# Attention starts after 8 of 17 operand blocks, and the other 9 are split inside its first unit

**Profiler page.** How to read it: one execution, slowest core, us unless ns; L and a number is a source line. 1 busy time by engine, 2 the same in 40 slices (tenths; PEclk the granted TensorE clock), 3 DMA queues, 4 the chain that set the end, 5 groups by cost and what they waited for, 6 DMA issues and landing times.

```text
span 966.4 us, 16231 instructions
## 1 busy us (share of the span) xinstructions
PE 865.3 (90%) x6195; PEld 217.3 (22%) x6195; DVE 774.1 (80%) x960; ACT 831.7 (86%) x965; POOL 83.2 (9%) x116
## 2 busy tenths in 40 slices
PE   2515999999999999999999999999999999997667
PEld 2303111111111111111111111111111111115466
DVE  4544997689658999899989998999899989963435
ACT  1742999999999999999999999999999999990134
POOL 4646000000000000000000000000000000000235
PEclk9756999999999999999999999999999999997679
DMA  6873620000005400000054000000000000004330
GB/s 198 263 231 59 156 78 1 1 2 1 2 11 61 52 1 2 1 1 2 6 64 53 1 2 1 2 1 1 2 1 2 1 1 2 1 1 124 104 105 17
DMA packets 35509, 38.91 MB, mean 40 GB/s; under 512 B 2838, under 2 KB 32057, under 8 KB 34656
## 3 DMA queue, kind: packets, MB, share of 16 engines
q1 hardware_dynamic: 34560, 36.21, 15.8%
q0 software_dynamic: 864, 1.59, 0.5%
HBM read 27.47 MB, written 10.77 MB: 40 GB/s over the span
## 4 chain that ended last, share of the span: by engine, by line
PE 69%; ACT 14%; issue 6%; DMA 4%; DVE 4%; POOL 2%; SPq 1%; ACTq 0%; POOLq 0%; DVEq 0%
PE O L659 36%; PE S L618 23%; ACT work L891 13%; PE O L618 4%; PE S L857 2%; DMA kst<-k_parts 2%; DMA k_parts<-scratch 2%; PE S L866 1%; PE O L701 1%; DVE scratch L987 1%; PE O L729 1%; POOL slot_rows L596 1%; POOL scratch L550 1%; DVE work L1137 1%; DVE rest L1114 0%
## 5 line engine op out<-in xcount | busy, mean ns | idle before, releaser
L891 ACT ACTIVATE work<-S 128x1024 f32<-128x1024 f32 x844 | 776.1, 1110 | 26.7 <-PE S L618 25.5
L659 PE MATMUL O<-work,vres 128*9 128x512 f32 x3436 | 459.1, 597 | 0.0
L618 PE MATMUL S<-qst,kst 51*128 51x512 bf16 x1672 | 308.3, 387 | 18.4 <-DMA qst<-bound_rows 2.4
L618 PEld LDWEIGHTS S<-qst,kst 51*128 51x128 bf16 x1672 | 74.3, 93 | 485.9 <-ACT work L891 481.8
L1019 DVE TENSOR_SCALAR scratch<-O 128x512 int32<-128x512 f32 x138 | 95.2, 690 | 66.8 <-PE O L618 63.4
L1041 DVE SCALAR_TENSOR_TENSOR scratch<-scratch 128x1024 f32<-128x1024 f32 x92 | 112.1, 1219 | 0.0
L1051 DVE SCALAR_TENSOR_TENSOR scratch<-scratch 128x1024 f32<-128x1024 f32 x92 | 111.8, 1216 | 0.0
L1046 DVE SCALAR_TENSOR_TENSOR scratch<-scratch 128x1024 f32<-128x1024 f32 x92 | 111.8, 1215 | 0.0
L1057 DVE SCALAR_TENSOR_TENSOR scratch<-scratch 128x1024 f32<-128x1024 f32 x69 | 84.1, 1218 | 0.0
L659 PEld LDWEIGHTS O<-work,vres 128*9 128x9 f32 x3436 | 53.8, 88 | 120.0 <-issue 91.9
L618 PE MATMUL O<-qst,kst 51*128 51x512 bf16 x184 | 69.9, 380 | 0.0
(11 more groups left out here) (156 smaller groups left out, 440.2 us busy)
## 6 DMA issues: line engine op xcount, KB each, us to landing
kst<-k_parts SPq DMA_DIRECT2D x36, 236.0 KB
work<-in_ctx_dram SPq DMA_DIRECT2D x10, 640.0 KB, 6.7
k_parts<-scratch SPq DMA_DIRECT2D x14, 384.0 KB, 5.2
kst<-in_L_ffn_w_dram SPq DMA_DIRECT2D x16, 256.0 KB, 4.6
slot_rows<-blank SPq DMA_DIRECT2D x15, 129.0 KB, 6.5
vres<-slot_rows SPq DMA_DIRECT2D x5, 387.0 KB, 6.5
kst<-k_parts SPq DMA_DIRECT2D x12, 140.0 KB
qst<-q_parts SPq DMA_DIRECT2D x12, 128.0 KB
```

Source lines behind the costliest of these rows:

```text
L618: return nc.tensor.matmul(S[:, bank, :] if bank < S_SLOTS * TAKE else O[:, 1, :], kst[r, 2 * (g % 2) + j // 2, t * P:(t + 1) * P], qst[r, ...
L659: return nc.tensor.matmul(O[32 * j:32 * j + D + 1, 0, :], v, p, start=start, stop=stop, tile_position=(0, 32 * j))
L891: nc.scalar.activation(probs[:, p0:p0 + count, :], S[:, s0:s0 + count, :], ACT.Exp).then_inc(exp_done, 1)
```

**Starting point.**

- median of the timed runs: 963.98 us
- the profiled execution's own time: 968.26 us
- its span in the trace: 966.4 us
- ScalarE busy: 831.7 us, 86%
- TensorE busy: 865.3 us, 90%
- VectorE busy: 774.1 us, 80%
- GpSimd busy: 83.2 us, 9%
- mean granted TensorE clock: 0.948 of full speed

**Computes.**

```python
h = layernorm(x)
q, k, v = split(h @ w_qkv.T)              # 16 heads of 8
k, v = concat(ctx[:, :128], k), concat(ctx[:, 128:], v)
attn = softmax((q * 8 ** -0.5) @ k.T)
x = x + tanh(g_xattn) * ((attn @ v) @ w_proj.T + b_proj)
x = x + tanh(g_ffn) * one_of_8_experts(layernorm(x))   # argmax router, gelu, d_ff 512
```

**Change tried.** The order of the blocks becomes queries, the tokens' keys, then the context. Eight blocks are split before attention; the other nine are turned and split inside unit 0, at the steps of `BLOCK_STEPS`, in bank `O[:, 1]` that the polynomial also uses, parts 1 and 2 by VectorE. Unit 0 has 8 polynomial sets for 10, and unit 1 has 12 for 10, so both totals stay 92 and 844. Group 0's stacked keys are loaded in seven chunks. The context values come in seven pieces through a ring of three buffers during unit 0, and GpSimd copies them for ScalarE. The largest key comes from the untransposed context tiles. The fills of `kst` and `qst` go: the rows of ones are written by DMA from a small tile, and the identity is made by VectorE and one matmul. The first square root table is loaded early. The bound is computed on 4 x 16 partitions of 256 columns for 16 of 1024. The diff is cut; semaphores, names and the fallback path are left out.

```diff
+POLY_N = (8,) + (12,) * (UNITS - 1)
+POLY_AT = tuple(tuple(range(2, 2 + 9 * n, 9)) for n in POLY_N)
+POLY_MAX = max(POLY_N)
...
 LAG, FIRST_LAG, POLY_LAG, NEXT_LAG, SECOND, SUMS_AT, COPY_AT = 3, 4, 19, 11, 2, 8, 2
+EARLY_BLOCKS = 8
+BLOCK_STEPS = (0, 4, 8, 17, 28, 39, 50, 61, 72)
+FIRST_STEPS = (12, 23, 34, 45, 56, 67, 77, 85)
 POLY_STEPS = (-14, -6, 2, 19, 27, 35, 43, 51, 59, 67, 75, 83)
-POLY_STEP = [8 * i if u == 0 else LUT_FIRST[u] + POLY_STEPS[i] for u in UNITS_ALL for i in range(POLY_N[u])]
+POLY_STEP = [FIRST_STEPS[i] if u == 0 else LUT_FIRST[u] + POLY_STEPS[i] for u in UNITS_ALL for i in range(POLY_N[u])]
...
+BLOCK_AT = {step: EARLY_BLOCKS + i for i, step in enumerate(BLOCK_STEPS)}
...
+        parts = work[:, 16 * BANK:22 * BANK].bitcast(BF16).rearrange("p (n i k) -> p n i k", n=4, i=3)
...
-        ORDER = ([("c", b) for b in range(4)] + [("q", 0), ("q", 1), ("k", 0), ("k", 1)]
-                 + [("c", b) for b in range(4, CBLOCKS)])
+        ORDER = [("q", 0), ("q", 1), ("k", 0), ("k", 1)] + [("c", b) for b in range(CBLOCKS)]
...
-            return S[:, n % 6, 0:width(n)]
+            return S[:, n % 6, 0:width(n)] if n < EARLY_BLOCKS else O[:, 1, 0:width(n)]
...
+        K_CUTS = (0, 8, 24, 32, 40, 48, 56, NT)
+        CHUNKS = len(K_CUTS) - 1
...
+        def load_ones(sp, b):
+            for par in range(2):
+                rows = kst[64 * par + SHIFT:64 * par + ROWS, b:b + 2, :].rearrange("r b (n k) -> r (b n) k", k=P)
+                source = ones_sq[64 * par:64 * par + 3, :].rearrange("r (o k) -> r o k", o=1).broadcast_to([3, 2 * NT, P])
+                sp.dma_start(rows, source).then_inc(ones_in, 16)
...
+            def load_chunk(c, blocks):
+                for n in blocks:
+                    sp.wait_ge(parts_out[n % 4], outs(n) + 16)
+                load_keys(sp, 0, K_CUTS[c] * P, K_CUTS[c + 1] * P, k_chunk_in[c])
+            def load_values(i):
+                if i >= V_RING:
+                    sp.wait_ge(values_done, i - V_RING + 1)
+                tiles = slice(V_STAGE * i, V_STAGE * i + value_tiles(i))
+                sp.dma_start(v_ring[i % V_RING][:, 0:value_tiles(i), :], ctx_main[:, tiles, C:2 * C]).then_inc(ctx_values_in[i % V_RING], 16)
+            for n in range(4):
+                write_parts(n)
+            for n in range(2):
+                sp.wait_ge(parts_out[n], 16)
+            load_queries(sp, 0, 2, q_first_in)
+            load_chunk(0, (2, 3))
+            write_parts(4)
+            sp.wait_ge(bound_parts, 1)
+            for j in range(4):
+                sp.dma_start(mp[:, :, QUARTER * j:QUARTER * (j + 1)].rearrange("i h k -> h i k"),
+                             mparts[32 * j:32 * j + HEADS, :, :]).then_inc(mp_out, 16)
+            write_parts(5)
+            sp.wait_ge(mp_out, 64)
             for par in range(2):
                 sp.dma_start(qst[64 * par + SHIFT:64 * par + ROWS, :, :],
-                             mp.rearrange("i (w a) k -> a i w k", a=2)[par]).then_inc(q_stack_in, 16)
-            for slot in range(4):
-                sp.wait_ge(parts_out[slot], outs(BLOCKS - 1 - (BLOCKS - 1 - slot) % 4 + 4))
-            sp.wait_ge(k_stack_in, 16 * K_LOADS)
-            load_keys(sp, 0, K_CUTS[1], K_CUTS[2])
+                             mp.rearrange("i (w a) k -> a i w k", a=2)[par]).then_inc(bound_in, 16)
+            write_parts(6)
+            write_parts(7)
+            load_values(0)
+            load_chunk(1, (4, 5, 6, 7))
+            load_values(1)
+            load_values(2)
+            write_parts(8)
+            write_parts(9)
+            load_chunk(2, (8, 9))
+            load_values(3)
+            write_parts(10)
+            load_values(4)
+            write_parts(11)
+            load_chunk(3, (10, 11))
+            load_values(5)
+            load_values(6)
+            write_parts(12)
             sp.wait_ge(last_ones, GH)
             with nc.allow_non_contiguous_dma(reason="2 KB, once"):
                 for j in range(GH):
                     sp.dma_start(vlast[32 * j:32 * j + REST, :, 32 * j:32 * j + D],
                                  ctx_in[0, CT * P:CTX, C:2 * C].rearrange("k (g j d) -> j k g d", j=GH, d=D)[j]).then_inc(last_values_in, 16)
+            write_parts(13)
+            load_chunk(4, (12, 13))
+            write_parts(14)
+            write_parts(15)
+            load_chunk(5, (14, 15))
+            write_parts(16)
+            load_chunk(6, (16,))
+            load_queries(sp, 2, PAIRS, q_rest_in)
...
-            nc.gpsimd.memset(kst[:, 0:2, :].bitcast(I32), ONES_PAIR).then_inc(consts_done, 1)
-            nc.gpsimd.memset(qst[:, :, :].bitcast(I32), 0).then_inc(consts_done, 1)
...
+            def keep_values(i):
+                first, count = TT + V_STAGE * i, value_tiles(i)
+                pool.wait_ge(ctx_values_in[i % V_RING], 16 * (i // V_RING + 1))
+                nc.gpsimd.tensor_copy(vres[:, first:first + count, :, 0:D],
+                                      v_ring[i % V_RING][:, 0:count, :].rearrange("p t (h d) -> p t h d", d=D)).then_inc(values_done, 1)
...
+            for n in range(EARLY_BLOCKS):
+                part3(n)
...
+            part3(8)
+            keep_values(0)
+            part3(9)
+            keep_values(1)
+            part3(10)
+            keep_values(2)
+            keep_values(3)
+            part3(11)
+            keep_values(4)
+            keep_values(5)
+            part3(12)
+            keep_values(6)
+            pool.wait_ge(values_done, V_STAGES)
             pool.wait_ge(v_self_out, 2)
-            for g in range(GROUPS):
-                for e in POLY_AT[g]:
-                    h = GH * g + 2 * (e % 2)
-                    rows = vres[:, e // 2, h:h + 2, :].rearrange("p a d -> p (a d)")
-                    nc.gpsimd.tensor_scalar(rows, rows, LEAD / 2, None, ALU.mult).then_inc(v_scaled, 1)
+            for i in range(POLY_MAX):
+                scale_values(0, i)
+            for n in range(13, BLOCKS):
+                part3(n)
...
+            def context_in_step(n, step):
+                polys = sum(s < step for s in POLY_STEP)
+                if polys:
+                    pe.wait_ge(taken, 2 * polys)
+                pe.wait_ge(rest_done, n)
+                context_block(pe, n)
...
+                if base == 0 and step in BLOCK_AT:
+                    context_in_step(BLOCK_AT[step], step)
...
+            nc.scalar.activation(unread[:, 0:1], one[:, :], ACT.Sqrt).then_inc(act_step, 1)
...
+            def split_block(n):
+                w = width(n)
+                dve.wait_ge(block_ready, n + 1)
+                dve.wait_ge(parts_out[n % 4], outs(n))
+                nc.vector.tensor_copy(part_slots[n % 4][:, 0, 0:w], bank_of(n)).then_inc(late1_done, 1)
+                dve.wait_ge(late1_done, n - EARLY_BLOCKS + 1)
+                dve.wait_ge(part3_done, n - 1)
+                nc.vector.tensor_tensor(rest[:, n % 2, 0:w], bank_of(n), part_slots[n % 4][:, 0, 0:w], ALU.subtract).then_inc(rest_done, 1)
+                dve.wait_ge(rest_done, n + 1)
+                nc.vector.tensor_copy(part_slots[n % 4][:, 1, 0:w], rest[:, n % 2, 0:w]).then_inc(late2_done, 1)
...
+                    if u0 + u == 0:
+                        for step in BLOCK_STEPS:
+                            if (POLY_STEP[i - 1] if i else -1) < step < POLY_STEP[i]:
+                                split_block(BLOCK_AT[step])
...
+            filled = 1
+            while filled < P:
+                step = nc.vector.tensor_scalar(count[:, filled:2 * filled], count[:, 0:filled], float(filled), None, ALU.add)
+                filled *= 2
+                if filled < P:
+                    link(step)
+            step.then_inc(counted, 1)
+            nc.vector.memset(vres[:, :, :, D:D + 1], 1.0).then_inc(value_ones, 1)
+            dve.wait_ge(counted, 1)
+            dve.wait_ge(partition_no, 1)
+            nc.vector.tensor_tensor(ident[:, :], count, O[:, 0, 0:P], ALU.is_equal).then_inc(ident_done, 1)
...
+            def largest(i):
+                dve.wait_ge(ctx_keys_in[i], 16)
+                nc.vector.tensor_reduce(kcol[:, i, :], ctx_k[:, i * STAGE:(i + 1) * STAGE, :].rearrange("p t c -> p c t"),
+                                        axis=AX.X, op=ALU.max, apply_absolute_value=True).then_inc(ctx_column, 1)
...
+            largest(0)
+            split_early(0)
+            largest(1)
+            split_early(1)
+            dve.wait_ge(q_scaled, 2)
+            nc.vector.tensor_scalar(qabs.bitcast(I32), qsc[:, :].bitcast(I32), MAGNITUDE, 0, ALU.bitwise_and, ALU.bitwise_or).then_inc(qabs_done, 1)
+            largest(2)
+            split_early(2)
+            largest(3)
+            split_early(3)
+            largest(4)
+            dve.wait_ge(tail_in, 32)
+            nc.vector.tensor_scalar(kcol[:, CT // STAGE, :].bitcast(I32), tail[:, :].bitcast(I32), MAGNITUDE, 0, ALU.bitwise_and, ALU.bitwise_or).then_inc(ctx_column, 1)
```

(216 more changed lines are left out.)

191 lines of the change are left out of this document (73 added, 118 removed).

**Estimate beforehand.** The prediction took attention to be bound by ScalarE, whose 844 exponentials are busy 776.1 us. From 964 us it took off 45 for the earlier start and added 3 for unit 0's loss: 922 us, range 910 to 937.

**After the run.** New time over old: 0.9715, so faster.

| | before | after |
|---|---|---|
| median of the timed runs | 964.48 us (4 runs, 963.04 to 970.29) | 938.52 us (4 runs, 937.10 to 940.55) |
| ratio, 95% interval | | 0.9715, 0.9694 to 0.9736 |
| profiled execution's own time | 968.26 us | 938.58 us |
| its span | 966.4 us | 936.7 us |

The kernel is 26 us faster. The forecast was 922 us, and its range ended at 937. Taken as a ratio, to the 963.98 us that it started from, the range ended at 0.972, so the result lies at its very end. The profiled execution of before took 3.8 us more than its median, so the two spans differ by 29.7 us where the medians differ by 26.0.

A forecast was written before the change was run, and what follows sets the result against it.

The forecast's parts named there:

- 45 us earlier: Start of attention: the first exponential comes near 44 us instead of 88.81, which is 45 us earlier.
- The layer norm's end near 9 to 11 us: Prologue: the normalised rows are ready near 9 to 11 us, since the fills go; identity near 4 us.
- VectorE then has about 15 us ... near 27, the bound to about 32: Prologue: VectorE's column maxima, four blocks' splits and copies end near 27 us; narrower bound ops end about 32.
- only block 4's parts ahead of it on SyncE: Prologue: SyncE sends block 4's parts, then four pieces of bound rows; the trip takes a little over 9.4 us.
- I count 3 us of loss: Unit 0: extra transposes, splits and a possibly late key chunk, less two polynomial sets, lose 3 us in all.
- 4 us on TensorE's transposes: Unit 0: TensorE turns 35 tiles, costing about 4 us; two polynomial sets fewer return nearly 2.
- a late key chunk: Unit 0: the second key chunk, needed some 15 us after the start, may be a few microseconds late.
- The rival, that late chunks cost over 45 us,: Unit 0: chunks queued behind part writes and value loads on SyncE each arrive late; about 970 us, slower given 0.03.

**Why the prediction was right on the main path, and where it came out 16 us too low.**

**The main cause of the 26 us is that attention starts 40.2 us earlier, at 48.57 us for 88.81.** The prediction said 45 us earlier, on the ground that ScalarE's 844 exponentials set the pace and stay as they are. They did: 776.1 us busy before, 776.5 after. With GpSimd's identity and the two fills put back in front, the start moved by 11.4 us and the time by 12.0. From the end of the layer norm that run needed 35.7 us to the first exponential and the kernel before 65.5: that 29.8 us belongs to the rest of the change together, above all to splitting 8 blocks for 17, to moving the values into unit 0 and to the shorter bound. These were not undone one by one, so how they share it stays open.

**The layer norm's end near 9 to 11 us: right in size, short in its reason.** It ended at 9.9 us, for 23.35 before. The prediction gave the missing fills as the reason. With the fills alone put back they began at 12.12 us, behind the layer norm, and left it at 2.14 us. The start moved 3.2 us, because SyncE now waited for the first fill, and the time by 2.0 us, which the two intervals do not separate from nothing. With the late identity beside them they fell on the layer norm, and its eight operations took 9.48 us. The identity at 4.1 us is what took the layer norm out of the fills' way. The Trainium skill ("SBUF — State Buffer", "Who interferes with whom") says that VectorE's two-port operations and GpSimd exclude each other from one pair of ports, and that `tensor_reduce` never contends on trn2. The runs agree: under the first fill a reduce took 2.43 us, 2.40 without the fill, while the one-input `tensor_scalar` operations were held up.

**"VectorE then has about 15 us ... near 27, the bound to about 32": too low, and it was not the path.** From the layer norm's end to the bound's factor VectorE took 22 us. The column maxima took 2.3 us each, 11.7 in all; the factor was there at 32.09 us and the bound's parts at 35.50. But with three maxima left out the parts came at 29.90 us and the first exponential at 48.23 instead of 48.57. The step that failed is that VectorE's work sets when the bound goes out, with only block 4's parts ahead of it on SyncE. SyncE's queue set it. From 15.28 to 39.05 us its rows cover 3.08 + 3.88 + 2.34 + 4.58 + 4.49 + 5.00 = 23.4 of 23.8 us. Of these 19.7 are issues, one close behind the other, among them 24 loads of queries and keys that the prediction did not count. The other 3.7 are a wait for GpSimd's part 3 of block 3, which came late because ScalarE had stood 4.21 us for SyncE's write of block 0 to land. The bound's rows stand behind all that, and from their first issue at 39.49 us to the first exponential it took 9.1 us, where it took 9.4 before. So the start came 4.6 us later than forecast (48.6 for 44).

**"I count 3 us of loss" in unit 0: the mis-sized term.** Attention lasts 7.8 us longer. The prediction put 4 us on TensorE's transposes. With the stall below removed they were still all there, and attention was 0.9 us longer than before the change; turned twice, with the stall in place, they did not raise the median (936.74 us). It expected a late key chunk, and that was seen: TensorE waited 1.6 us for one at 61.4 us, 12.8 us after the start. What it missed is the value path: seven pieces through three buffers, asked for behind the key chunks, and the scaling of the polynomial sets' values held until the last is kept. That left ScalarE idle for 6.65 us in three pieces, ahead of 99.12, 101.49 and 103.78 us. With the pieces asked for earlier, nothing else changed, the kernel took 931.37 us and attention 782.9 us, against 782.0 before the change.

**The rival, that late chunks cost over 45 us,** did not come near: all idle time of ScalarE after its start is 12.2 us, 7.5 more than before.

The sum as measured in the spans is 40.2 earlier, 7.8 lost in attention, 2.7 lost behind it: 29.7 us for the 42 of the forecast. The last term had no place in the prediction: the stretch after the last exponential took 98.3 us for 95.6. In the other runs' profiles with the same code there it took 96.4 to 98.5, and its cause stays open. The granted clock of that stretch was 0.77 of full speed for 0.80 before, but the run with GpSimd's identity and the fills had 0.80 too and took 97.6. The medians differ by 26.0 us and not by 29.7, since the profiled execution of before was 3.8 us above its median. That part of the miss comes from no step of the prediction.

**What to carry to other kernels.**

When a prologue is cut so that the main stage starts early, ask what the one issuing engine must still send, in program order, and what each issue waits for: here 19.7 us of issues and a wait of 3.7 us stood in the 24 us ahead of the bound's rows, and when VectorE's work was cut by 5.6 us the start moved by 0.3. Put what a wait for the last piece depends on ahead of bulk loads that are needed later; four moved lines gave 7 us. Work added to an engine that looks 98% busy can still be nearly free: 35 tiles turned on such a TensorE came with 0.9 us of longer attention once the stall was gone. Doubling the work tests its price only where no other stall can hide it, so take the stall out first.

**What the runs showed of the hardware.**

One load of keys took SyncE 0.26 to 0.30 us in most cases, twelve of them 4 to 5 us. The write of a block's parts (384 KB) took 0.36 to 0.54 us of SyncE in many places, 5.92 us in one (54.77 us), and 8.06 us at the same place with the value pieces moved. The same 64 KB write of `proj_t` took 0.51 us in the kernel before and 3.88 us here. Busy DMA engines do not explain it: in the 0.51 us they were busy to 0.90 and moved 315 GB/s, in the 3.88 us to 0.15 and 29 GB/s. It stood right behind the two loads of the rows of ones; what made it long was not tested. The Trainium skill ("DMA: Bandwidth & Descriptors", "Issuing engines are not separate DMA queues") calls the sequencer's time to start a DMA "usually small relative to the DMA itself". The 0.54 us of block 2's write, which landed 3.7 us after its start, agree; the 3.88 of 6.8 us of `proj_t` do not, and the 19.7 us of issues were most of what the start of attention waited for. Whether sending the bound's rows from another engine would start attention sooner was not tried.

A column maximum over ten tiles of f32 in SBUF (1280 elements per partition, read across the tiles) took 2.3 to 2.4 us, 1.8 ns an element, where the kernel before reduced 512 elements of a PSUM bank in 0.68 us, 1.3 ns an element.
